# Linear attention with an FP4 feed-forward on one core: h's transpose between k's second and third chunks, one copy of q in the turn ahead, x's chain between the additions of k, x's residual loaded during the exchange

## The chip, the cores and the metric

One Trainium2 chip, of which the kernel uses one core. Times are device microseconds (us) of one execution. The engines are TensorE (PE; its weight loads are PEld), VectorE (DVE), ScalarE (ACT), GpSimd (POOL) and SyncE (SP), which here only issues DMAs. The metric is the median of the runs.

## The reference, cut to what matters

Input x is 32 x 256 tokens of width 128, float32; there are 64 heads of width 64.

```python
q = relu(x @ Wq) * 64**-0.5; k = relu(x @ Wk); v = x @ Wv     # per token: 64 heads x 64
kv  = einsum('bsid,bsjd->bsdj', k, v)        # reference's own form, per token
out = einsum('bsid,bsdj->bsij', q, kv) / (einsum('bsid,bsd->bsi', q, k.sum(axis=2)) + 1e-6)
x = layernorm(x + out.reshape(b, s, 4096) @ Wo + bo)
# feed-forward: every operand of the three products goes through fp4 (E2M1), blocks of 16
h = silu(fp4(x) @ fp4(w_gate).T) * (fp4(x) @ fp4(w_up).T)     # 128 -> 352
x = layernorm(x + fp4(h) @ fp4(w_down).T)
```

## The kernel before, in words

The 8192 tokens are 64 tiles of 128. The kernel runs 68 turns of a software pipeline, written out by hand for every engine: in turn n tile n has its projections v, k and q (`front`), tile n-1 its attention products (`attend`), tile n-2 the output projection Wo (`mid`), tile n-3 the first layer norm, the quantisation of x and gate and up (`back`), and tile n-4 the down projection and the second layer norm (`end`). Each engine executes its own list in order; semaphores alone tie them together. The lists stand in the functions `iteration` of the five blocks, and `run_tiles` calls them.

Float32 operands of the large products are split into a bf16 high and low part, and each product is three matmuls (`three`, L361 to L363). The high part is a copy by ScalarE, the low part the difference: by VectorE for v and x, by POOL for q (`q_lo`, L1068) and the output (`o_lo`, L1078).

PSUM has three slots of two banks for the chunks of v, k, q and for the out groups, in a fixed rotation (`USES`, `wait_slot`), and two banks TB0 and TB1 for everything small: transposes, the sum of k, Y, gate, up (H) and the down projection (DN).

The steps that matter here, in one turn:

- **PE** (`iteration` of the tensor block): v's four chunks, x's transpose, k's four chunks with `h_transpose` (L427) before the last, `down` (L434), q's first chunk, out group 0, `k_sum` (L445), out group 1, `xq_transpose` (L452), gate and up (L460, L461), and then the rest of q, the out groups and Wo. `k_sum` waits for VectorE's third fold of k. `down` waits for `hq_copy`.
- **ScalarE**: `k_first` (L552), then the copies `q_stay` (L564) of q into the block-diagonal operand q_bd, three per turn, with `hq_copy` (L571) between the second and the third. The argument l is the part (0 high, 1 low), a the half. Out group 0 needs all three, a fourth by POOL (`q_stay` there, L1115), and four DMAs by SP (`q_move`).
- **VectorE**: residual 1 and its statistics, `v_lo`, `x_one` (L855, which writes x1), then `k_add` 1 to 3 (L763), into which x's quantisation (x_max L862, x_lo L787, x_scale L868, x_recip L874, x_norm L830, x_top L824, x_step L889, x_round L896, x_grid L901) and the folds of k (L774) are woven, `residual_2` (L906), `q_scale` (L798), `scale_o` (L816) and h's own chain.
- **POOL**: `rstd_1`, `h_back` (L1134), `q_stay`, `x_back` (L1128), `rstd_2`, then q_lo and o_lo in alternation with `x_bias` (L1123) among them. x_bias adds the bias to x_res, which the next turn's residual 1 reads. x_back multiplies the quantised x by its scales and feeds `xq_transpose`.
- **SP**: two exchanges between the partition halves, of the output (o) and of v, each of three DMAs (`move` steps 0, 1, 2), each of which waits until its predecessor has landed; x_in and x_res are loaded between them, behind o's step 2.

Of the kernel before, what the change touches and what calls it, by code (L numbers as in the profile page):

```python
# [35 lines left out]
DH = 64  # L36
HALF = DH // 2
T = 128
# [11 lines left out]
NC = HALF // EC  # L50
G = 8
NG = S // G
# [67 lines left out]
def attention_ffn(nc, x, wq, wk, wv, wo, bo, w_gate, w_up, w_down, out):  # L120
    NT = x.shape[0] * x.shape[1] // T
    x_t = x.rearrange("b s c -> (b s) c")
# [3 lines left out]
    with ctx:  # L126
# [24 lines left out]
        x_res = sb("x_res", [T, DIM])  # L151
# [106 lines left out]
        @block.sync  # L258
        def _(sp):
            gu = gu_raw.rearrange("p (g q k) -> p g q k", g=2, k=DIM)  # L260
            sp.dma_start(x_in[:, :], x_t[0:T, :]).then_inc(s_x, 16)
            for g, w in enumerate((w_gate, w_up)):
                sp.dma_start(gu[0:WP, g], w.rearrange("(q p) k -> p q k", p=WP)).then_inc(s_fload, 16)
            for k, w in (("v", wv), ("k", wk), ("q", wq)):
                sp.dma_start(stage[k], w).then_inc(s_wload[k], 16)
            for j in range(2):
                sp.dma_start(stage["o"][j * HEADS:(j + 1) * HEADS, :],
                             wo.rearrange("(i j e) n -> j i (e n)", j=2, e=HALF)[j]).then_inc(s_wload["o"], 16)
            sp.dma_start(dn_raw, w_down).then_inc(s_dload, 16)

            sp.dma_start(bo_b[:, :], bo.partition_broadcast(P)).then_inc(s_store, 16)
            sp.wait_ge(s_xps, 1)
            sp.dma_start(x_in[:, :], x_t[T:2 * T, :]).then_inc(s_x, 16)

            osw = swap[0:64, 0:2 * S * HALF].rearrange("p (l f r) -> p l f r", l=2, f=NE)
            vsw = swap[64:128, :].rearrange("p (l e) -> p l e", l=2)
            o4 = [o[:, :].rearrange("p (l f b r) -> p l b f r", l=2, f=NE, b=2) for o in o_st]
            v4 = [v[:, :].rearrange("p (l b e) -> p l b e", l=2, b=2) for v in v_st]

            def move(blocks4, stage_, done, count, step):  # L280

                dst, src = ((stage_, blocks4[64:128, :, 0]), (blocks4[64:128, :, 0], blocks4[0:64, :, 1]),
                            (blocks4[0:64, :, 1], stage_))[step]
                if count:
                    sp.wait_ge(done, count)
                sp.dma_start(dst, src).then_inc(done, 16)

            def q_move(l, par):

                e = (1 - par) * HALF  # L290
                sp.dma_start(qbd[par * 64:par * 64 + 64, l, :, par, e:e + HALF, :].rearrange("p k e s -> p k (e s)"),
                             qnat[e * 2:e * 2 + 64, l, par].rearrange("p k e s -> p k (e s)")).then_inc(s_qbd, 16)

            def iteration(t):
                if t.attend:
                    sp.wait_ge(s_qlo, (t.n * NC))
                    q_move(1, 0)
                    q_move(1, 1)
                if t.mid:
                    groups, om = ((t.m + 1) * NG), [(t.m * 48 + 16 * i) for i in range(3)]  # L300
                    sp.wait_ge(s_ohi, groups)
                    sp.wait_ge(s_olo, groups)
                    move(o4[t.par], osw, s_oswap, om[0], 0)
                if t.front:
                    vm, chunks = [(t.n * 48 + 16 * i) for i in range(3)], ((t.n + 1) * NC)
                    sp.wait_ge(s_vhi, chunks)
                    sp.wait_ge(s_read["v"], chunks)
                    move(v4[t.par], vsw, s_vswap, vm[0], 0)
                if t.mid:
                    move(o4[t.par], osw, s_oswap, om[1], 1)  # L310
                if t.front:
                    move(v4[t.par], vsw, s_vswap, vm[1], 1)
                if t.mid:
                    move(o4[t.par], osw, s_oswap, om[2], 2)
                if t.live(-2):
                    sp.wait_ge(s_xps, t.n + 2)
                    sp.dma_start(x_in[:, :], x_t[bass.ts(t.n + 2, T), :]).then_inc(s_x, 16)
                if t.mid:
                    if t.back:
                        sp.wait_ge(s_r1, t.b + 1)  # L320
                    sp.dma_start(x_res[:, :], x_t[bass.ts(t.m, T), :]).then_inc(s_xres, 16)
                if t.front:
                    move(v4[t.par], vsw, s_vswap, vm[2], 2)
                if t.end:
                    sp.wait_ge(s_yo, t.e + 1)
                    sp.dma_start(out_t[bass.ts(t.e, T), :], y_out[:, :]).then_inc(s_store, 16)
                if t.front:
                    if t.attend:
                        sp.wait_ge(s_done["out"], ((t.o + 1) * NG))
                    else:  # L330
                        sp.wait_ge(s_clear, 2)
                    sp.wait_ge(s_qhi, ((t.n + 1) * NC))
                    q_move(0, 0)
                    q_move(0, 1)

            run_tiles(iteration)
            sp.wait_ge(s_store, 16 * (NT + 1))


        @block.tensor  # L340
        def _(pe):
# [121 lines left out]
            def iteration(t):  # L463
                project(t, "v", 0)
                project(t, "v", 1)
                if t.is_(0):
                    pe.wait_ge(s_ffnw, 1)
                project(t, "v", 2)
                project(t, "v", 3)
                x_transpose(t)  # L470
                project(t, "k", 0)
                project(t, "k", 1)
                project(t, "k", 2)
                h_transpose(t)
                project(t, "k", 3)
                if t.is_(1):
                    transpose_down_weights()
                down(t)
                project(t, "q", 0)
                out_group(t, 0)  # L480
                k_sum(t)
                out_group(t, 1)
                xq_transpose(t)
                gate_up(t)
                project(t, "q", 1)
                out_group(t, 2)
                out_group(t, 3)
                project(t, "q", 2)
                out_group(t, 4)
                out_group(t, 5)  # L490
                wo_part(t, 0)
                wo_part(t, 1)
                project(t, "q", 3)
                out_group(t, 6)
                wo_part(t, 2)
                out_group(t, 7)
                wo_part(t, 3)
                wo_part(t, 4)
# [5 lines left out]
        def _(act):  # L504
# [50 lines left out]
            def q_stay(t, l, a):  # L555
# [4 lines left out]
                else:  # L560
# [3 lines left out]
                nc.scalar.copy(qbd[rows, l, :, a, e:e + HALF, :].rearrange("p k e s -> p k (e s)"),  # L564
                               qnat[rows, l, a].rearrange("p k e s -> p k (e s)")).then_inc(s_qstay, 1)

            def hq_copy(t):
                if t.end:
                    act.wait_ge(s_hps, t.e + 1)
                    for i, (k0, kn) in enumerate(DOWN):  # L570
                        last = nc.scalar.copy(hqT[0:kn, i, :], TB1[0:kn, i * T:(i + 1) * T])  # L571
                    last.then_inc(s_hqT, 1)
# [69 lines left out]
            def iteration(t):  # L642
# [8 lines left out]
                if t.is_(0):  # L651
                    weight_o_hi()
                q_stay(t, 1, 0)
                q_stay(t, 0, 1)
                hq_copy(t)
                q_stay(t, 0, 0)
                norm_o(t, 0)
# [22 lines left out]
                norm_o(t, 6)  # L680
                q_hi(t, 3)
                norm_o(t, 7)
                o_hi(t, 6)
                o_hi(t, 7)

# [10 lines left out]
        def _(dve):  # L696
# [272 lines left out]
            def iteration(t):  # L969
# [8 lines left out]
                    weight_lo("q")  # L978
                x_one(t)
                v_lo(t, 3)  # L980
                k_add(t, 1)
                x_max(t)
                k_add(t, 2)
                x_lo(t)
                x_scale(t)
                k_add(t, 3)
                x_recip(t)
                x_norm(t)
                residual_2(t)
                x_top(t)  # L990
                k_fold(t, 0)
                x_step(t)
# [1 line left out]
                x_round(t)  # L994
                k_fold(t, 2)
                x_grid(t)
                recip(t, 0, 1)
                stats_2(t)
                q_scale(t, 0)
# [19 lines left out]
                scale_o(t, 5)  # L1019
                q_scale(t, 3)  # L1020
                h_round(t)
                recip(t, 6, 2)
                scale_o(t, 6)
                h_grid(t)
                scale_o(t, 7)
                if t.is_(0):
                    down_quantise()

# [4 lines left out]
        def _(pool):  # L1033
# [103 lines left out]
            def iteration(t):  # L1137
                rstd_1(t)
                h_back(t)
                q_stay(t)  # L1140
                x_back(t)
                rstd_2(t)
                q_lo(t, 0)
                o_lo(t, 0)
                o_lo(t, 1)
                q_lo(t, 1)
                o_lo(t, 2)
                o_lo(t, 3)
                x_bias(t)
                q_lo(t, 2)  # L1150
                o_lo(t, 4)
                o_lo(t, 5)
                q_lo(t, 3)
                o_lo(t, 6)
                o_lo(t, 7)
# [26 lines left out]
```

## Time and profile before

| | before |
|---|---|
| median of 3 runs (lowest, highest) | 2271.95 us (2269.57 to 2275.17) |
| the profiled execution | 2271.46 us |
| its span, first to last instruction | 2269.7 us |
| busy: PE / DVE / ACT / POOL | 2050.3 / 1805.8 / 1618.7 / 1690.7 us |
| share of the span | 90% / 80% / 71% / 74% |
| mean granted TensorE clock | 0.985 of full speed |
| DMA share of 16 engines | 61.9% |

A turn in the middle of the run repeats to some hundredths of a microsecond, so one turn, read closely, tells of sixty. Busy shares alone don't tell what bounds it: on an engine with an in-order list, what counts is which wait ends last at each step. In the views a start time and a duration are given; neighbouring instructions of one engine overlap by a little under 0.1 us, as the next begins while the last one drains, so the cost of an instruction in a row is the distance between two starts.

### The profile page before, as it was taken

The page shows a single profiled execution, that of the slowest core. Times are in us where ns is not written, and L with a number is a line of the kernel's source. Part 1 is how long each engine was busy: PE and PEld are TensorE (multiplying, and loading weights), DVE is VectorE, ACT ScalarE, POOL GpSimd, SP SyncE. Part 2 cuts the span into 40 slices and gives each one's busy share as a digit, 9 for nine tenths or more (in the row PEclk, how much of TensorE's full clock was granted, in tenths as well). Part 3 has the DMA queues.
Part 4 walks back from the last instruction along what each step waited for, and adds up shares of the span by engine and source line. Part 5 has one row for each costly group of instructions (what it writes and reads, how often), then busy time and mean ns, then how long its engine had stood idle before and what let it go on. Part 6 is the DMA issues. An engine that isn't in the chain of part 4 may idle for free.

```text
span 2269.7 us, 88816 instructions
## 1 busy us (share of the span) xinstructions
PE 2050.3 (90%) x37963; PEld 1961.0 (86%) x37963; DVE 1805.8 (80%) x3359; ACT 1618.7 (71%) x3210; POOL 1690.7 (74%) x2192
## 2 busy tenths in 40 slices
PE   4799999999999999999999999999999999999975
PEld 3788998898898898898899899899899889889874
DVE  6778888888888888888888887888888888888873
ACT  4667777777777777777777777777777777777761
POOL 4577787787787787787787778778778778778772
PEclk9999999999999999999999999999999999999996
DMA  6467656666656666756756766765765665665661
GB/s 194 95 133 151 139 127 146 141 130 142 148 125 139 147 132 134 156 126 133 159 124 134 153 132 129 155 133 127 152 137 127 148 141 127 143 146 126 139 130 33
DMA packets 523216, 308.32 MB, mean 136 GB/s; under 512 B 275590, under 2 KB 497734, under 8 KB 522310
## 3 DMA queue, kind: packets, MB, share of 16 engines
q1 hardware_dynamic: 522822, 302.65, 61.9%
q8 instruction: 298, 4.88, 0.9%
q14 instruction: 96, 0.79, 0.1%
HBM read 17.38 MB, written 4.19 MB: 10 GB/s over the span
## 4 chain that ended last, share of the span: by engine, by line
PE 55%; POOL 18%; issue 9%; ACT 9%; DVE 6%; DMA 2%; SPq 0%; DVEq 0%; ACTq 0%; POOLq 0%
PE ps L408 15%; PE ps L361 12%; PE ps L363 12%; PE ps L362 12%; POOL o_st L1078 8%; POOL q_nat L1068 7%; ACT q_bd L564 6%; DVE q L798 3%; PE ps L434 3%; DVE o L816 2%; ACT hqT L571 2%; POOL small L1086 2%; PE ps L445 1%; DMA x_in<-in_L_attn_x 1%; ACT ks L577 1%
## 5 line engine op out<-in xcount | busy, mean ns | idle before, releaser
L1078 POOL TENSOR_TENSOR o_st<-o,o_st 128x256 bf16<-128x256 f32 x1024 | 659.8, 679 | 5.9 <-ACT o_st L639 5.9
L1068 POOL TENSOR_TENSOR q_nat<-q,q_nat 128x512 bf16<-128x512 f32 x512 | 590.3, 1176 | 33.2 <-ACT q_nat L597 32.9
L639 ACT CAST o_st<-o 128x256 bf16<-128x256 f32 x1024 | 358.4, 403 | 214.8 <-DVE o L816 211.0
L361 PE MATMUL ps<-v_st,q_bd 128*128 128x66 bf16 x4096 | 456.3, 198 | 42.9 <-DVE o L816 37.5
L361 PEld LDWEIGHTS ps<-v_st,q_bd 128*128 128x128 bf16 x4096 | 419.7, 114 | 61.9 <-DVE o L816 56.3
L362 PE MATMUL ps<-v_st,q_bd 128*128 128x66 bf16 x4096 | 454.0, 198 | 0.0
L363 PE MATMUL ps<-v_st,q_bd 128*128 128x66 bf16 x4096 | 452.5, 197 | 0.0
L816 DVE TENSOR_TENSOR o<-ps,rec 128x512 f32<-128x512 f32 x512 | 344.5, 683 | 120.7 <-POOL o_st L1078 110.2
L362 PEld LDWEIGHTS ps<-v_st,q_bd 128*128 128x128 bf16 x4096 | 417.5, 116 | 0.2 <-issue 0.2
L363 PEld LDWEIGHTS ps<-v_st,q_bd 128*128 128x128 bf16 x4096 | 416.8, 115 | 0.0
L408 PE MATMUL ps<-w_o,o_st 128*128 128x128 bf16 x6144 | 376.9, 220 | 3.4 <-DMA o_st<-swap 3.4
L781 DVE TENSOR_TENSOR v_st<-ps,v_st 128x1024 bf16<-128x1024 f32 x256 | 312.4, 1223 | 76.9 <-ACT v_st L540 63.3
L361 PE MATMUL ps<-xT,w_q 128*128 128x128 bf16 x2048 | 357.6, 219 | 9.9 <-DVE q L798 9.7
L564 ACT COPY q_bd<-q_nat 64x2048 bf16<-64x2048 bf16 x192 | 363.5, 1893 | 3.9 <-POOL q_nat L1068 0.8
L361 PE MATMUL ps<-xT,w_v 128*128 128x128 bf16 x2048 | 350.7, 220 | 12.2 <-DVE v_st L781 6.2
L363 PE MATMUL ps<-xT,w_q 128*128 128x128 bf16 x2048 | 357.2, 219 | 0.0
L362 PE MATMUL ps<-xT,w_q 128*128 128x128 bf16 x2048 | 357.2, 219 | 0.0
L408 PEld LDWEIGHTS ps<-w_o,o_st 128*128 128x128 bf16 x6144 | 352.4, 114 | 4.4 <-DMA o_st<-swap 4.4
L361 PE MATMUL ps<-xT,w_k 128*128 128x128 bf16 x2048 | 352.0, 220 | 0.0
L362 PE MATMUL ps<-xT,w_k 128*128 128x128 bf16 x2048 | 351.9, 220 | 0.0
L363 PE MATMUL ps<-xT,w_k 128*128 128x128 bf16 x2048 | 351.8, 220 | 0.0
L362 PE MATMUL ps<-xT,w_v 128*128 128x128 bf16 x2048 | 350.6, 220 | 0.0
(129 smaller groups left out, 5334.4 us busy)
## 6 DMA issues: line engine op xcount, KB each, us to landing
q_bd<-q_nat SPq DMA_DIRECT2D x256, 256.0 KB, 3.9
swap<-v_st SPq DMA_DIRECT2D x64, 576.0 KB, 5.1
v_st<-v_st SPq DMA_DIRECT2D x64, 576.0 KB, 5.6
v_st<-swap SPq DMA_DIRECT2D x64, 576.0 KB, 5.4
swap<-o_st SPq DMA_DIRECT2D x64, 512.0 KB, 4.9
o_st<-o_st SPq DMA_DIRECT2D x64, 512.0 KB, 6.8
o_st<-swap SPq DMA_DIRECT2D x64, 512.0 KB, 5.5
x_in<-in_L_attn_x SPq DMA_DIRECT2D x64, 64.0 KB, 5.3
```

The source lines that it names most:

```text
L361: nc.tensor.matmul(dst, lhs(0), rhs(0), start=True, stop=False)
L362: nc.tensor.matmul(dst, lhs(0), rhs(1), start=False, stop=False)
L363: return nc.tensor.matmul(dst, lhs(1), rhs(0), start=False, stop=True)
L408: last = nc.tensor.matmul(Y, omat[t.par][:, lo, j // EB, :, j % EB], womat[:, lw, j, :], start=(j == 0 and k == 0), stop=(j == HALF - 1 an ...
L434: last = nc.tensor.matmul(DN, hqT[0:kn, c, :], w_dn[0:kn, c, :], start=(c == 0), stop=(c == len(DOWN) - 1))
L564: nc.scalar.copy(qbd[rows, l, :, a, e:e + HALF, :].rearrange("p k e s -> p k (e s)"), qnat[rows, l, a].rearrange("p k e s -> p k (e s)")). ...
L639: last = nc.scalar.copy(ost[1 - t.par][:, 0, :, a, g * G:(g + 1) * G, :], src[:, a])
L781: nc.vector.tensor_tensor(lo, slot_cols(("v", c)).rearrange("p e t -> p t e"), hi, ALU.subtract).then_inc(s_read["v"], 1)
L798: nc.vector.scalar_tensor_tensor(out=q32[:, c % QR, :].rearrange("p (e t) -> p e t", t=T), in0=slot_cols(("q", c)), scalar=0.0, in1=ks[:, ...
L816: nc.vector.tensor_tensor(o32[:, g % OR, :].rearrange("p (s b e) -> p s b e", b=2, e=HALF), slot_cols(("out", g))[:, :, 0:PW].rearrange("p ...
L1068: last = nc.gpsimd.tensor_tensor(qnat[:, 1, a, :, e, :], src[:, a], qnat[:, 0, a, :, e, :], ALU.subtract)
L1078: last = nc.gpsimd.tensor_tensor(lo[:, :, a], src[:, a], hi[:, :, a], ALU.subtract)
```

## The change

- PE: h's transposes go ahead of k's third chunk instead of its fourth.
- ScalarE: the copy q_stay(0, 1) is taken out of the turn in which its tile is attended and done at the end of the turn before (`q_stay_next`), once the last out group has read q_bd.
- VectorE: x_max goes ahead of k_add(1), x_scale ahead of k_add(2), x_recip behind it, x_norm ahead of k_add(3); residual_2 goes from there to behind x_grid. Near the end recip(6, 2) is split in two, with scale_o(6) between, and h_grid goes behind scale_o(7).
- SP: x_res is loaded behind v's step 0 instead of behind x_in. POOL: x_bias goes ahead of x_back.

```diff
@@ SP
                     move(v4[t.par], vsw, s_vswap, vm[0], 0)
                 if t.mid:
+                    if t.back:
+                        sp.wait_ge(s_r1, t.b + 1)
+                    sp.dma_start(x_res[:, :], x_t[bass.ts(t.m, T), :]).then_inc(s_xres, 16)
+                if t.mid:
                     move(o4[t.par], osw, s_oswap, om[1], 1)
@@
                     sp.dma_start(x_in[:, :], x_t[bass.ts(t.n + 2, T), :]).then_inc(s_x, 16)
-                if t.mid:
-                    if t.back:
-                        sp.wait_ge(s_r1, t.b + 1)
-                    sp.dma_start(x_res[:, :], x_t[bass.ts(t.m, T), :]).then_inc(s_xres, 16)
@@ PE
                 project(t, "k", 1)
+                h_transpose(t)
                 project(t, "k", 2)
-                h_transpose(t)
                 project(t, "k", 3)
@@ ScalarE
+            def q_stay_next(t):
+                if not t.front:
+                    return
+                if t.attend:
+                    act.wait_ge(s_done["out"], (t.o + 1) * NG)
+                else:
+                    act.wait_ge(s_clear, 2)
+                act.wait_ge(s_qhi, (t.n + 1) * NC)
+                nc.scalar.copy(qbd[64:128, 0, :, 1, HALF:DH, :].rearrange("p k e s -> p k (e s)"),
+                               qnat[64:128, 0, 1].rearrange("p k e s -> p k (e s)")).then_inc(s_qstay, 1)
@@
                 q_stay(t, 1, 0)
-                q_stay(t, 0, 1)
                 hq_copy(t)
@@
                 norm_o(t, 7)
+                q_stay_next(t)
                 o_hi(t, 6)
@@ VectorE
                 v_lo(t, 3)
+                x_max(t)
                 k_add(t, 1)
-                x_max(t)
+                x_scale(t)
                 k_add(t, 2)
+                x_recip(t)
                 x_lo(t)
-                x_scale(t)
+                x_norm(t)
                 k_add(t, 3)
-                x_recip(t)
-                x_norm(t)
-                residual_2(t)
                 x_top(t)
@@
                 x_grid(t)
+                residual_2(t)
                 recip(t, 0, 1)
@@
-                recip(t, 6, 2)
+                recip(t, 6, 1)
                 scale_o(t, 6)
+                recip(t, 7, 1)
+                scale_o(t, 7)
                 h_grid(t)
-                scale_o(t, 7)
@@ POOL
                 q_stay(t)
+                x_bias(t)
                 x_back(t)
@@
                 o_lo(t, 3)
-                x_bias(t)
                 q_lo(t, 2)
```

## Rows read from the trace of the kernel before

**Rows 1.** Busy time by stretch: ten turns, busy us (instructions), clock, DMA share

```profile
1043.94:1381.50 337.56, 316.19 (x5931) 303.51 (x5930) 275.78 (x521) 250.06 (x501) 260.98 (x341) 1.00 0.65 138
```

**Rows 2.** Waits of PE in the same ten turns: us, times, longest

```profile
PE ps L434 <- ACT hqT L571: 10.8, 10, 1.1
PE ps L361 <- DVE o L816: 5.3, 20, 0.4
```

**Rows 3.** Timeline of PE, the turn that begins at 1043.94: start, us, what

```profile
1053.43 0.50 PE L427 MATMUL ps<-ident,h 128*128 128x128 f32 x3
...
1056.35 0.38 PE L434 MATMUL ps<-w_dn,hqT 128*128 128x128 f32 x1 [1.08 <-ACT hqT L571]
...
1059.41 0.49 PE L445 MATMUL ps<-k_acc,both 128*128 128x128 f32 x2
```

**Rows 4.** Timeline of VectorE, the same turn

```profile
1053.44 0.28 DVE L862 TENSOR_REDUCE xsc<-x 128x8 f32<-128x128 f32 x1
1053.64 1.22 DVE L763 SCALAR_TENSOR_TENSOR k_acc<-ps,k_acc 128x1024 f32<-128x1024 f32 x1
1054.78 0.28 DVE L787 TENSOR_TENSOR xT<-ps,xT 128x128 bf16<-128x128 f32 x1
1054.97 0.16 DVE L868 TENSOR_SCALAR xsc<-xsc 128x8 f32<-128x8 f32 x1
1055.31 1.22 DVE L763 SCALAR_TENSOR_TENSOR k_acc<-ps,k_acc 128x1024 f32<-128x1024 f32 x1 [0.17 <-PE ps L363]
1056.45 0.19 DVE L874 RECIPROCAL xsc<-xsc 128x8 f32<-128x8 f32 x1
1056.68 0.29 DVE L830 SCALAR_TENSOR_TENSOR xq<-x,xsc 128x128 f32<-128x128 f32 x1
...
1057.53 0.28 DVE L824 TENSOR_TENSOR xm<-xq,consts 128x128 int32<-128x128 int32 x1
1057.73 0.69 DVE L774 TENSOR_TENSOR k_acc<-k_acc 128x512 f32<-128x512 f32 x1
...
1059.07 0.29 DVE L774 TENSOR_TENSOR k_acc<-k_acc 128x128 f32<-128x128 f32 x1
```

**Rows 5.** Timeline of ScalarE, the same turn

```profile
1051.88 3.81 ACT L564 COPY q_bd<-q_nat 64x2048 bf16<-64x2048 bf16 x2
1055.71 0.59 ACT L571 COPY hqT<-ps 128x128 f32<-128x128 f32 x3
```

**Rows 6.** Timeline of POOL, the same turn

```profile
1050.95 3.60 POOL L1115 TENSOR_TENSOR q_bd<-q_nat,consts 64x2048 bf16<-64x2048 bf16 x1 [0.65 <-DVE x L855]
1059.70 0.41 POOL L1128 TENSOR_TENSOR xq<-xq,xsc 128x128 f32<-128x128 f32 x1 [5.16 <-DVE xq L901]
...
1072.48 0.46 POOL L1123 TENSOR_TENSOR x_res<-x_res,bo_b 128x128 f32<-128x128 f32 x1
```

**Rows 7.** Timelines of VectorE and of POOL in turn 64

```profile
2198.02 0.86 DVE L855 SCALAR_TENSOR_TENSOR x<-r,mv,small 128x128 f32<-128x128 f32 x1 [3.99 <-POOL small L1086]
...
2199.24 3.53 DVE L868 TENSOR_SCALAR xsc<-xsc 128x8 f32<-128x8 f32 x1
...
2197.95 0.78 POOL L1134 TENSOR_TENSOR h<-h,hsc 128x352 f32<-128x352 f32 x1
2199.14 3.60 POOL L1115 TENSOR_TENSOR q_bd<-q_nat,consts 64x2048 bf16<-64x2048 bf16 x1 [0.41 <-DVE x L855]
```

**Rows 8.** All instructions of line 855: duration in ns, min/median/max

```profile
L855 DVE SCALAR_TENSOR_TENSOR x<-r,mv,small x64: 340/342/865, 139.1 to 2246.8; 128x128 f32<-128x128 f32 x64
```

**Rows 9.** Timeline of SP's queue, the turn from 1043.94

```profile
1051.89 0.59 SPq L286 DMA_DIRECT2D swap<-v_st  x1
```

**Rows 10.** DMA issues of that turn: count, KB, us to landing

```profile
swap<-v_st SPq DMA_DIRECT2D x1, 576.0 KB, 5.2
```

**Rows 11.** All DMAs that write x_res: us from issue to landing

```profile
DMA to landing us min/median/max: 4.0/5.4/6.5
```

**Rows 12.** Waits over the whole run: us, times, longest

```profile
PEld ps L361 <- ACT q_bd L564: 5.4, 4, 1.6
```

## The prediction

> **What bounds the kernel now.** I read four views in this order: the busy times of a stretch, the waits of TensorE, the timelines of the engines in one turn, and the end of the run. A steady turn lasts 337.56 / 10 = 33.76 us and TensorE is busy in 31.62 us of it, at full granted clock [rows 1]. So TensorE sets the pace, and what can be won lies in the 2 us per turn in which it stands still, plus whatever other engines then stop hiding. The largest single wait, 1.08 us in every turn, is the down projection waiting for ScalarE's copy of h's transpose [rows 2, 3].
>
> Why that copy is late: PE transposes h after k's third chunk, at 1053.43, but ScalarE is inside two q copies from 1051.88 to 1055.69 and gets to hqT only at 1055.71 [rows 3, 5]. The reader should see a second, hidden limit 3 us later. k_sum, the matmul that adds up k, starts at 1059.41, 0.05 us after VectorE's last fold ended (1059.07 + 0.29 = 1059.36) [rows 3, 4]. It shows no idle time because PE arrives at about the same moment. So when PE comes earlier, k_sum doesn't follow unless VectorE's chain also ends earlier. Behind k_sum, ks, the first scaling of q, x's transpose and the POOL work of the turn all hang on this moment; I take the rest of the turn to move rigidly with it. **The period changes by as much as k_sum moves against the start of v's projection.** All times below are of the turn that begins at 1043.94.
>
> **Part 1, q's copy into the turn ahead and h's transpose one chunk earlier.** Without q_stay(0,1), ScalarE ends q_stay(1,0) at 1051.88 + 3.81/2 = 1053.79, copies hqT in 0.59 to 1054.4, and does the last q copy to about 1056.3 [rows 5]. The transposes, issued before k2, are done by then. Down may start as soon as k3 ends, so its 1.08 us go; the first out group, then at about 1057.4, finds q_bd complete. The copy's 1.9 us now lie after norm_o(7), in front of o_hi(6) and o_hi(7). Those wait for scale_o(6) there for about a microsecond, so they slip by less than the copy's length and the next turn's v_hi(0) by next to nothing; ScalarE has idle time again before the next chunk of v. Cost on the path: 0 (upper bound 0.1 per turn). The k2 chunk ends later by the transposes, 0.34 to 0.50 us [rows 3].
>
> **Part 2, x's chain between the additions of k.** This decides. With residual_2 out of the way, the chain from the start of k_add(2) to the end of k_fold(2) is: k_add(2) 1.14 (1053.64 to 1054.78), x_recip 0.11 (0.19 less the 0.08 by which neighbours overlap), x_lo 0.19, x_norm 0.21 (0.29 less 0.08), k_add(3) 1.14 (1055.31 to 1056.45), x_top 0.20, and from k_fold(0) to the end of k_fold(2) 1.63 (1057.73 to 1059.36): 4.62 us [rows 4]. Today it takes 5.72, because it waits for k3 and for down. What matters is when k_add(2) starts. By PE it could at about 1053.64 + 0.36 = 1054.0.
>
> But x_scale now stands before it, where x_max was, at 1053.44. In the last turns that instruction, a tensor_scalar over 8 elements, took 3.53 us instead of 0.16 because POOL's q copy was running: it ended at 2202.77, 0.03 after POOL's (2199.14 + 3.60) [rows 4, 7]. In the steady turn POOL's copy runs from 1050.95 to 1054.55 [rows 6]. Before, x_scale came at 1054.97, safely behind it; now it falls inside. So x_scale ends at 1054.58, k_add(2) starts at 1054.50 (1054.58 if nothing overlaps), the folds end at 1054.50 + 4.62 = 1059.12, and k_sum starts at 1059.17 instead of 1059.41: **0.24 us gained per turn, not 1.08.** The reductions and additions that read PSUM aren't held by POOL (x_max took 0.28 and k_add 1.22 while the copy ran [rows 4]), so moving x_max alone is free; it fills an idle stretch before k_add(1).
>
> The Trainium skill, "SBUF — State Buffer", section "Who interferes with whom", says that VectorE's tensor_scalar in its two-port mode and GpSimd take one shared port pair as an exclusive lock for a whole instruction. By that rule, the trace agrees with 3.53 us. The same section says that it also goes the other way, the engine that issues first blocking the other; no row here shows POOL waiting for VectorE. With that half x_bias waits for the fold under way and then holds the next, which is my forecast for part 3; without it, it would hold a fold at once, which costs the same or a little less.
>
> **Part 3, x_res during the exchange and x_bias ahead of x_back.** SP issues x_res after the first v move: 1051.89 + 0.6 = 1052.5 [rows 9]. It is behind that move on the queues, which lands at 1051.89 + 5.2 = 1057.1 [rows 10]; by x_res's own median of 5.4 it lands at 1057.9, by its extremes (4.0 and 6.5) at 1056.5 or 1059.0 [rows 11]. POOL is idle there for 5.16 us [rows 6], so x_bias (0.46) runs at 1057.2 to 1058.0 plus 0.1. x_back needs it done by about 1059.5, so POOL itself loses nothing. But at just that time VectorE does x_top and the folds, which read two SBUF operands, and the one such operation that met a POOL operation was held: x_one took 0.86 us, from 2198.02, ending 0.15 after POOL's h_back (2197.95 + 0.78), against a median of 0.34 over all turns [rows 7, 8]. Held likewise, the fold chain loses up to 0.46, less some 0.1 of overlap: 0.25 if x_bias comes during k_add(3)'s last tenths, 0.36 if it comes between two folds, 0 if POOL starts before 1056.8 or has to wait until the folds are over. I take 0.33, from the likeliest landing. Then k_sum is at 1059.17 + 0.33 = 1059.50, **0.09 us per turn later than now**. The x_bias that leaves POOL's second half frees some 0.4 us there (it takes 0.46 [rows 6]), but PE's waits for scale_o, 0.53 us per turn, are those of the fourth and fifth out groups, ahead of it [rows 2], and it waits for no slot after them, so this is worth 0. SP: o move 1, y's store and v move 2 come behind or lose an x_res in front of them; the output exchange is needed 2 to 3 us after it lands, so 0. SP's wait for r1 is met at the turn's start. Splitting the last recip and putting h_grid behind scale_o(7): 0 in steady turns, since POOL takes h 5 us later.
>
> **Turns outside the steady state.** In four turns (1 to 3 and 64) the first out group waits for ScalarE's q copy, 5.4 us in all [rows 12]. Turns 1 and 2 have no x chain; I estimate that they keep 1.7 us of their share, as far as the folds allow, and that turn 3, whose x_scale is already held, loses 0.5: -1.2 us. At the end turn 64 wins 0.4 on POOL, and scale_o(6), freed from the wait for the last norm, lets the last lo parts and the exchange begin about 1.1 us sooner (an estimate; its bound is the length of two such scalings, 1.4). Together -2.7 us (bounds -5 and 0).
>
> **The sum.** 60 turns have all the parts (4 to 63). 60 x (+0.09) = +5.4, less 2.7, gives +2.7 us on the profiled execution's 2271.46 (its span 2269.7 and 1.8 around it): 2274.2. The median of the runs, 2271.95, is 0.5 above that execution; I give **2274 us**. Own range of this case: hold 0.25 to 0.41, so k_sum 0.01 to 0.17 later, 2268 to 2280.
>
> **Rivals.**
> - **A, nothing is held.** If x_scale isn't blocked and x_bias harms nobody, k_add(2) starts at 1054.0, k_sum at 1058.67, 0.74 earlier: 60 x 0.74 + 2.7 = 47 us, 2224. Against it stand the 3.53 us; for it only that this is one case of x_scale itself.
> - **B, x_scale held, x_bias not colliding.** POOL gets its turn only after the folds, or x_res lands outside them. 60 x 0.24 + 2.7 = 17 us, 2254. For it: the back-to-back VectorE chain overlaps by 0.08 at each step and may leave POOL no opening, and x_grid's result is wanted only 0.4 us later. Against: x_one was held.
> - **C, slower: full handover prices.** x_bias costs its whole 0.46 and the 0.08 of lost overlap, and x_scale ends without overlap (0.08): the folds end at 1059.12 + 0.08 + 0.54 = 1059.74, k_sum 0.38 later than now: 60 x 0.38 - 2.7 = +20, 2292. It turns into a slowdown by more than 0.3% (6.8 us) when k_sum starts after 1059.57, 0.16 later than now, that is once the hold exceeds 0.40.
> - **D, down still waits.** If h's transpose waited for POOL's h_back (over before POOL's q copy starts at 1050.95, well ahead [rows 6]) or ScalarE were late again, nothing would be won at down, but k_sum is bound elsewhere, so the total would be my forecast or worse. I see no row for it.
>
> **How the numbers follow.** Forecast 0.45, A 0.08, B 0.25, C 0.18, others (D, a late x_res in front of x_back) 0.04. 0.3% is about what a measurement of this kernel can tell from no change. Faster by more: A, B and a little of the forecast's lower edge, 0.36. Slower by more: C, others and the forecast's upper edge, 0.24. Within: 0.40. The range holds the forecast, B and C and leaves out A: 2250 to 2291.
>
> **What would show it.** Down's wait for hqT gone from PE's list (step 1). x_scale's median duration near 1.1 us, ending with POOL's q copy (step 2); 0.16 would mean A. VectorE's x_top, x_step or a fold longer by some 0.3 us while x_bias runs, and k_sum waiting for the folds for more than half a microsecond (step 3). x_bias running after x_grid means B. The forecast is wrong if k_sum isn't the moment that carries the turn, which a new wait of the out groups would show.

## The result, and the profile after

The changed kernel takes 2288.48 us (median of 5 runs, 2283.44 to 2291.99) against 2271.87 us; the ratio is 1.007, 95% interval 1.0051 to 1.0089. It is slower by 16.6 us. The profiled execution took 2289.26 us with a span of 2287.5. The page, busy time of TensorE and the granted clock in 40 slices:

```profile
PE 2078.0 (91%) x37963; PEld 1985.8 (87%) x37963; DVE 1842.8 (81%) x3423; ACT 1591.0 (70%) x3210; POOL 1712.7 (75%) x2192
PEclk9899999999999999999999999999999999999986
```

PE is busy for 28 us more with the same 37963 matmuls: it didn't only wait, it ran slower. The mean granted clock over the span is 0.965 instead of 0.985, and the slices are too coarse to show it. Cut into single turns (from the first matmul of v's projection to the next), the trace has two kinds of turn. Windows: length, busy us (instructions) of PE, PEld, DVE, ACT and POOL, granted clock, DMA share, GB/s:

```profile
1053.29:1087.00 33.71, 31.49 (x596) 30.34 (x595) 28.57 (x54) 24.71 (x51) 27.11 (x36) 1.00 0.66 141
1120.68:1155.50 34.82, 32.92 (x596) 31.24 (x595) 27.73 (x53) 24.39 (x51) 26.29 (x34) 0.95 0.62 133
1138.24:1141.65 3.41, 3.41 (x17) 2.21 (x17) 2.29 (x5) 2.80 (x7) 3.12 (x6) 0.50 0.86 183
```

The first is a quiet turn, 33.71 us against 33.76 before [rows 1]: a little *faster*. The second is 1.11 us longer, and the third line is a piece of it: a stretch of 3.41 us in which the granted clock is 0.50, that is 1.2 instead of 2.4 GHz. I call such a stretch a clock drop. There are 24 in turns 3 to 62, all starting 15.5 to 17.7 us into a turn; the kernel before has none in these turns (both kernels have longer ones in the first turns and in the last). Their turns last 34.4 to 34.9 us, some 1.05 more than a quiet one: **24 x 1.05 = 25 us**. The rest is mostly a small gain. Turns 4 to 62 together take 2012.0 us against 1993.3 before, 18.7 more, although 23 drops alone cost 24: the typical quiet turn is 0.06 us shorter, the mean one 0.1. From turn 63 on the run is 2.7 us shorter, and before turn 4 it is 1.8 longer, one drop included.

Down's wait for hqT, 1.08 us in each turn of before [rows 2, 3], is gone. In its place stands another one; waits of PE in ten turns from 1038 on:

```profile
PE ps L445 <- DVE k_acc L785: 11.7, 10, 1.2
PE ps L460 <- ACT xqT L598: 4.7, 9, 0.5
PE ps L361 <- DVE o L827: 3.5, 14, 0.4
```

k_sum now waits 1.17 us for the folds. VectorE in the quiet turn, to be laid beside [rows 4] (add 9.35 to the times there):

```profile
1062.84 1.09 DVE L879 TENSOR_SCALAR xsc<-xsc 128x8 f32<-128x8 f32 x1
1063.84 1.21 DVE L774 SCALAR_TENSOR_TENSOR k_acc<-ps,k_acc 128x1024 f32<-128x1024 f32 x1
...
1065.44 1.21 DVE L774 SCALAR_TENSOR_TENSOR k_acc<-ps,k_acc 128x1024 f32<-128x1024 f32 x1
1066.58 0.28 DVE L835 TENSOR_TENSOR xm<-xq,consts 128x128 int32<-128x128 int32 x1
1066.77 0.68 DVE L785 TENSOR_TENSOR k_acc<-k_acc 128x512 f32<-128x512 f32 x1
1067.38 0.54 DVE L900 SCALAR_TENSOR_TENSOR xm<-xm,consts 128x128 f32<-128x128 f32 x1
...
1068.37 0.28 DVE L785 TENSOR_TENSOR k_acc<-k_acc 128x128 f32<-128x128 f32 x1
```

POOL in the same turn, beside [rows 6]:

```profile
1060.30 3.60 POOL L1127 TENSOR_TENSOR q_bd<-q_nat,consts 64x2048 bf16<-64x2048 bf16 x1 [0.61 <-DVE x L866]
1066.82 0.94 POOL L1135 TENSOR_TENSOR x_res<-x_res,bo_b 128x128 f32<-128x128 f32 x1 [2.92 <-DMA x_res<-in_L_attn_x]
```

Two holds are there. x_scale (L879) takes 1.09 us instead of 0.16 and ends at 1063.93, 0.03 after POOL's q copy (1060.30 + 3.60). And x_bias meets the folds: POOL is ready at 1066.82, but its instruction lasts 0.94 instead of 0.46 us, because k_fold(0) is running until 1067.45; then it runs to 1067.76, and x_step, dispatched at 1067.38, ends only at 1067.92, 0.26 late. So each engine waited for the other once. In the 58 turns from 4 to 61 it isn't always x_step that is held: by the trace it is in 41 turns, a fold in 10 and x_round in one, each time by 0.26 us or a little more. In the other six turns nothing is held and k_sum starts 0.26 us earlier.

PE at the same place, first the quiet turn, then the long one:

```profile
1068.71 0.38 PE L445 MATMUL ps<-k_acc,both 128*128 128x128 f32 x1 [1.17 <-DVE k_acc L785]
...
1136.09 0.49 PE L445 MATMUL ps<-k_acc,both 128*128 128x128 f32 x2 [1.21 <-DVE k_acc L785]
...
1138.05 1.33 PE L460 MATMUL ps<-w_gu,xqT 128*128 128x352 f32 x2 [0.53 <-ACT xqT L598]
1139.18 1.38 PE L461 MATMUL ps<-w_gu,xqT 128*128 128x352 f32 x2
```

k_sum starts at 15.42 of its turn (1068.71 - 1053.29), against 15.47 before: that is the 0.05 us that quiet turns win. In the long turn the clock falls 2.15 us after k_sum began, behind a wait of 1.21, one out group, one transpose and a wait of 0.53. Gate and up, of 352 columns each, then take 1.33 and 1.38 us; in the kernel before they took 0.83 and 0.76.

### The profile page after: what moved, and what is told of

Read it like the earlier page. It is cut to its first block, busy times and chain, and to the rows that moved or that the text cites. A ratio compares the mean times of both kernels' runs of the same rounds, so it can differ in the third digit from the quotient of the medians.

```text
span 2287.5 us, 88816 instructions
## 1 busy us (share of the span) xinstructions
PE 2078.0 (91%) x37963; PEld 1985.8 (87%) x37963; DVE 1842.8 (81%) x3423; ACT 1591.0 (70%) x3210; POOL 1712.7 (75%) x2192
## 4 chain that ended last, share of the span: by engine, by line
PE 57%; DVE 22%; POOL 12%; issue 5%; ACT 2%; DMA 2%; SPq 0%; DVEq 0%; POOLq 0%; ACTq 0%
PE ps L408 15%; PE ps L361 13%; PE ps L363 13%; PE ps L362 12%; DVE k_acc L774 10%; POOL o_st L1090 5%; POOL q_nat L1080 5%; DVE k_acc L785 3%; DVE q L809 2%; DVE o L827 2%; PE ps L460 2%; PE ps L445 1%; PE ps L461 1%; DMA x_in<-in_L_attn_x 1%; DVE xm L900 1%
## 5 line engine op out<-in xcount | busy, mean ns | idle before, releaser
L650 ACT CAST o_st<-o 128x256 bf16<-128x256 f32 x1024 | 349.5, 403 | 109.3 <-DVE o L827 104.5
L361 PE MATMUL ps<-xT,w_q 128*128 128x128 bf16 x2048 | 370.6, 224 | 9.7 <-DVE q L809 9.7
L362 PE MATMUL ps<-xT,w_q 128*128 128x128 bf16 x2048 | 369.1, 223 | 0.0
L363 PE MATMUL ps<-xT,w_q 128*128 128x128 bf16 x2048 | 368.0, 223 | 0.0
L361 PE MATMUL ps<-xT,w_v 128*128 128x128 bf16 x2048 | 355.1, 222 | 12.3 <-DVE v_st L792 6.4
L362 PE MATMUL ps<-xT,w_v 128*128 128x128 bf16 x2048 | 355.0, 221 | 0.0
L363 PE MATMUL ps<-xT,w_v 128*128 128x128 bf16 x2048 | 354.9, 221 | 0.0
```

The lines of the kernel that those rows point to most:

```text
L361: nc.tensor.matmul(dst, lhs(0), rhs(0), start=True, stop=False)
L362: nc.tensor.matmul(dst, lhs(0), rhs(1), start=False, stop=False)
L363: return nc.tensor.matmul(dst, lhs(1), rhs(0), start=False, stop=True)
L650: last = nc.scalar.copy(ost[1 - t.par][:, 0, :, a, g * G:(g + 1) * G, :], src[:, a])
```

## The experiments

Eight kernels ran beside the two. In the table the quiet turn is the typical one without a clock drop; k_sum's start is counted from the turn's start; both are read off the traces like the times above. The wait is PE's, in ten turns, divided by ten; the drops are stretches at 1.2 GHz in turns 3 to 62 of the profiled execution. Each ratio is to runs of the kernel before that were made beside it, with medians of 2272.5 us for e1 to e4 and 2270.2 for e5 to e8.

| kernel | median us | ratio to before (95%) | quiet turn | k_sum at | wait before k_sum | drops |
|---|---|---|---|---|---|---|
| before | 2271.9 | | 33.76 | 15.47 | 0 | 0 |
| after | 2288.5 | 1.007 (1.0051 to 1.0089) | 33.71 | 15.41 | 1.17 | 24 |
| e1_scale_behind | 2252.9 | 0.9914 (0.9897 to 0.993) | 33.44 | 15.16 | 0.96 | 5 |
| e2_bias_back | 2260.1 | 0.9948 (0.9933 to 0.9963) | 33.45 | 15.15 | 0.93 | 7 |
| e3_both | 2233.2 | 0.983 (0.9815 to 0.9844) | 33.18 | 14.90 | 0.70 | 0 |
| e4_fill | 2259.2 | 0.9942 (0.9927 to 0.9957) | 33.70 | 15.42 | 0.23 | 0 |
| e5_pe_act_only | 2253.5 | 0.9929 (0.9906 to 0.9953) | 33.40 | 15.10 | 0.90 | 6 |
| e6_vector_only | 2258.8 | 0.9951 (0.9936 to 0.9966) | 33.60 | 15.32 | 0 | 0 |
| e7_xres_only | 2284.4 | 1.0062 (1.0047 to 1.0077) | 34.02 | 15.74 | 0.25 | 0 |
| e8_xlo_ahead | 2229.0 | 0.9819 (0.9803 to 0.9835) | 33.12 | 14.84 | 0.63 | 0 |

### Is it the clock? PE kept busy in its wait

```diff
                 if t.front:
-                    pe.wait_ge(s_tree, (t.n + 1) * 3)
...
+                    if t.back and t.more:
+                        for i in range(16):
+                            nc.tensor.matmul(TB0[:, 0:T], wmat["k"][:, 0, i, :], xT[t.par][:, 0, :],
+                                             start=True, stop=True)
+                    pe.wait_ge(s_tree, (t.n + 1) * 3)
                     nc.tensor.matmul(TB0[:, 0:T], both[:, :], k_acc[:, 0:T], start=True, stop=True)
```

> The changed kernel with 16 more matmuls (128x128, bf16, 0.9 us in all) on PE in front of its wait for the folds, in turns 3 to 62; their result is overwritten by k_sum and nothing waits for them. They fit into PE's wait of 1.17 us. Theory 1: the stretches at 1.2 GHz inside the steady turns vanish although every other engine does what it did, all turns last 33.7 us, 2265 us. Theory 2: the long turns stay and the time is 2288 us; if the extra matmuls lengthen the turn instead, more than 2288.

It took 2259.2 us. The timeline of PE in one turn:

```profile
1089.15 1.06 PE L446 MATMUL ps<-xT,w_k 128*128 128x128 bf16 x16
1090.54 0.49 PE L448 MATMUL ps<-k_acc,both 128*128 128x128 f32 x2 [0.32 <-DVE k_acc L788]
```

The wait before k_sum in ten turns (us, times, longest):

```profile
PE ps L448 <- DVE k_acc L788: 2.3, 7, 0.3
```

1600 us in the middle of the run, first this kernel, then the changed one (columns as above):

```profile
400.00:2000.00 1600.00, 1536.64 (x28936) 1481.48 (x28934) 1346.49 (x2522) 1172.23 (x2369) 1253.11 (x1612) 1.00 0.65 139
```

```profile
400.00:2000.00 1600.00, 1502.20 (x27773) 1438.56 (x27771) 1319.72 (x2486) 1151.00 (x2342) 1239.29 (x1592) 0.98 0.64 137
```

The clock is 1.00 throughout instead of 0.98, and no turn from 4 to 62 lasts over 34.01 us. VectorE and POOL do what they did: x_scale takes 1.13 us in the median, as in the changed kernel, x_bias again holds x_step or a fold, and k_sum starts at the same 15.42. So 960 useless matmuls take 29 us off. Theory 1 stands: **what makes the change slower than before is the clock, and the clock no longer falls when PE has work in its wait before k_sum.** What this run doesn't separate is the idleness itself from the work that follows it, one out group of 66-column matmuls, a transpose and another wait: whether the drop needs them too isn't shown.

### Is k_sum what carries the turn, and do the two holds set it?

x_scale behind k_add(2) again (it then comes after POOL's q copy):

```diff
                 k_add(t, 1)
-                x_scale(t)
                 k_add(t, 2)
-                x_recip(t)
+                x_scale(t)
                 x_lo(t)
+                x_recip(t)
                 x_norm(t)
```

> The change, with x_scale behind k_add(2) again (and x_recip behind x_lo). Theory 1 (x_scale is held by POOL's q copy, and a long wait of PE before k_sum makes the granted clock fall): x_scale takes 0.16 instead of 1.13 us, k_add(2) starts at 10.0 of the turn instead of 10.55, k_sum at about 15.05 with x_bias still holding a fold, 0.36 earlier than in the changed kernel, PE's wait there falls from 1.17 to about 0.85, a quiet turn lasts 33.35 us, and the stretches at 1.2 GHz become rarer or vanish: 2244 us, up to 2265 if half of them stay. Theory 2 (the long turns have another cause, in the second half of the turn): turn lengths of 34.8 us stay as frequent as in the changed kernel and only the quiet turns get shorter, 2267 us.

x_res and x_bias in their old places, everything else as changed:

```diff
                     move(v4[t.par], vsw, s_vswap, vm[0], 0)
...
-                    sp.dma_start(x_res[:, :], x_t[bass.ts(t.m, T), :]).then_inc(s_xres, 16)
...
                     sp.dma_start(x_in[:, :], x_t[bass.ts(t.n + 2, T), :]).then_inc(s_x, 16)
...
+                    sp.dma_start(x_res[:, :], x_t[bass.ts(t.m, T), :]).then_inc(s_xres, 16)
...
                 q_stay(t)
-                x_bias(t)
                 x_back(t)
...
                 o_lo(t, 3)
+                x_bias(t)
```

> The change, with the load of x_res and x_bias back in their old places. Theory 1: no fold is held, x_step takes 0.28 instead of 0.54 us, the folds end 0.26 earlier, k_sum at 15.15, a quiet turn of 33.45 us; with few clock drops 2253 us, with as many as in the changed kernel 2275. Theory 2: as many long turns, 2275 us. If x_bias is not what lengthens x_step, quiet turns stay at 33.71.

And both of these edits at once:

> The change with both undone: x_scale behind k_add(2), x_res and x_bias in their old places. Theory 1: neither hold, k_sum at 14.65 to 14.7 of the turn instead of 15.47 in the kernel before, a quiet turn of 33.0 us, PE's wait before k_sum some 0.5 us, no clock drops: 2224 us, the time worked out for rival A. Theory 2: long turns remain, 2240 to 2250 us.

Each edit alone takes 0.26 to 0.27 us off the quiet turn, both together 0.53, and each time k_sum moves by nearly as much: from 15.41 to 15.16, 15.15 and 14.90. The two holds add up, and the turn follows k_sum. With both away, 2233.2 us, the waits of PE in ten turns are

```profile
PE ps L445 <- DVE k_acc L785: 7.0, 10, 0.7
PE ps L460 <- ACT xqT L598: 5.2, 10, 0.5
PE ps L361 <- DVE o L827: 5.1, 18, 0.4
```

and all instructions of x_scale (ns, min/median/max):

```profile
L879 DVE TENSOR_SCALAR xsc<-xsc x64: 160/161/3528, 143.2 to 2210.4; 128x8 f32<-128x8 f32 x64
```

against, in the changed kernel,

```profile
L879 DVE TENSOR_SCALAR xsc<-xsc x64: 171/1127/3528, 142.4 to 2267.4; 128x8 f32<-128x8 f32 x64
```

The three came out 7 to 9 us above what was expected (2244, 2253 and 2224), for two reasons. 5 and 7 drops were left in the first two. And in e1 and e3 the chain is 0.2 us longer than I had summed: x_scale, which now stands in it, adds 0.07, and x_norm, which needs x_recip's result and stands right behind it, starts 0.23 after it in e3 instead of 0.11; in e2, where x_lo stands between them, k_sum came at 15.15 as expected. With a wait of 0.9 to 1.0 us in each turn the drops are rare in these runs, with 0.7 there are none.

### Each part alone on the kernel before

PE's and ScalarE's part (h_transpose ahead of k's third chunk, q_stay_next):

> The kernel before with the PE and ScalarE parts of the change alone (h's transpose between k's second and third chunks, one copy of q in the turn ahead). Theory (k_sum carries the turn, bound by VectorE's chain): down starts at 11.2 of the turn instead of 12.4; the chain from k_add(2) at 10.03 no longer waits for down, so the folds end at about 15.03 and k_sum starts at 15.08 instead of 15.47: quiet turns of 33.38 us, 2246 us, some us more if PE's wait of 0.85 us before k_sum still brings a few clock drops. Rival (the parts belong together, and without VectorE's new order nothing is won): 2265 to 2272 us.

The waits of PE in ten turns:

```profile
PE ps L445 <- DVE k_acc L785: 9.0, 10, 0.9
PE ps L361 <- DVE o L827: 5.4, 20, 0.4
PE ps L460 <- ACT xqT L598: 5.2, 10, 0.5
```

2253.5 us; down's wait is gone, k_sum comes 0.37 earlier, and six drops cost some 6 us in the profiled execution, the slowest (the runs spread from 2249.2 to 2260.9). This part wins by itself.

VectorE's order alone:

> The kernel before with VectorE's new order alone. Theory: x_scale takes 1.13 us, held by POOL's q copy, k_add(2) starts at 10.55, the folds end at 15.1 to 15.2; PE still waits for hqT until 12.4 and reaches k_sum at 15.3, so it hardly waits there: quiet turns of 33.6 us, no clock drops inside them, 2264 us. If the stall of x_scale by itself made the turn longer: 2280 us or more.

The waits of PE in ten turns:

```profile
PE ps L434 <- ACT hqT L571: 10.8, 10, 1.1
```

All of x_scale there (ns, min/median/max):

```profile
L868 DVE TENSOR_SCALAR xsc<-xsc x64: 171/1133/3530, 142.9 to 2237.8; 128x8 f32<-128x8 f32 x64
```

2258.8 us. x_scale is held for 1 us in every turn, and yet the turn is 0.16 us shorter, because here the folds no longer wait for down, and PE reaches k_sum at 15.32 only. Its end, from turn 63 on, is 3.6 us shorter than before. I put that down to the split of the last recip, 1.1 to 1.5 in my sum, but this run has the new order of x's chain as well, and none separates the two. The stall isn't bad in itself; it only keeps the other part from paying.

The load of x_res during the exchange and x_bias ahead of x_back, alone:

> The kernel before with the load of x_res during the exchange and x_bias ahead of x_back alone. Theory: x_bias meets the folds and holds one of x_norm, x_top, x_step or a fold by 0.26 us, k_sum at 15.73, turns 0.26 us longer, 2287 us, and more if the extra wait of PE brings clock drops. Rival (x_bias finds POOL idle and costs nothing, its 0.46 us are won in POOL's second half): 2270 us.

The timelines of VectorE and of POOL in one turn:

```profile
1029.43 0.68 DVE L774 TENSOR_TENSOR k_acc<-k_acc 128x512 f32<-128x512 f32 x1
1030.03 0.55 DVE L889 SCALAR_TENSOR_TENSOR xm<-xm,consts 128x128 f32<-128x128 f32 x1
...
1029.98 0.46 POOL L1123 TENSOR_TENSOR x_res<-x_res,bo_b 128x128 f32<-128x128 f32 x1 [3.73 <-DMA x_res<-in_L_attn_x]
```

The waits of PE in ten turns:

```profile
PE ps L434 <- ACT hqT L571: 10.8, 10, 1.1
PE ps L460 <- ACT xqT L587: 5.2, 10, 0.5
PE ps L361 <- DVE o L816: 5.0, 18, 0.4
PE ps L445 <- DVE k_acc L774: 2.5, 10, 0.3
```

2284.4 us, 14 more than the 2270.2 before: in this turn x_step ends 0.26 late, and k_sum starts at 15.74. Over the 58 turns from 4 to 61 x_step is held in 26, x_top, x_grid or a fold in 31, by the same amount. This part alone is a loss in every turn, for an instruction of 0.46 us that was hidden where it stood. PE waits longer per turn here than in the changed kernel (1.08 + 0.25 + 0.5 and the out groups, 2.35 us against 1.99), but the 1.08 and the 0.25 stand apart, with q's first chunk and an out group between them, and there is not one drop in turns 3 to 62.

### A version that beats both

The version without holds, with x_lo, which reads PSUM, in the gap ahead of k_add(2):

```diff
                 k_add(t, 1)
+                x_lo(t)
                 k_add(t, 2)
                 x_scale(t)
-                x_lo(t)
                 x_recip(t)
```

> A version meant to beat both: the change with x_res, x_bias and x_scale back, and x_lo (which reads PSUM and isn't held by POOL) ahead of k_add(2), where VectorE waits 0.33 us for k's third chunk. Theory: x_lo's 0.20 us leave the chain, k_sum at 14.70 of the turn instead of 14.90, quiet turns of 32.98 us, no clock drops, 12 us less than the version with x_lo behind k_add(2), which took 2233: 2221 us. If PE has become the limit, the same 2233.

2229.0 us, 1.8% below the kernel before. Against the version without holds the times don't settle it (ratios to before of 0.9819 and 0.983, with overlapping intervals); the typical turn is 0.06 us shorter. k_sum moved by 0.06 only instead of 0.20: x_recip now waits for x_scale directly, so most of x_lo's place stays empty.

## Why the prediction was right or wrong

The forecast said a little slower, and the kernel is slower; that the direction agrees is luck. What the sum priced came out as a small gain, and what made the kernel slower isn't in the sum. The time's place in the range (2250 to 2291) doesn't mean that the reasons held either. By its steps:

- **Part 1 was right.** Down's wait is gone, the copy moved into the turn ahead costs nothing that shows, and in e5, which has this part alone, the turn is shorter by as much as k_sum is earlier (0.36 and 0.37).
- **x_scale's hold was right in place and size:** median 1.127 us (1.1 forecast), k_add(2) at 10.55 of the turn (10.56). Undoing it is worth 0.27 us per turn.
- **x_bias's hold was right in place, a little large in size:** 0.26 instead of 0.33 us. In e7, where it stands alone, k_sum is later by 0.27. POOL waits for a running fold too, which no row of before showed: x_bias took 0.94 us instead of 0.46. The Trainium skill, "SBUF — State Buffer", section "Who interferes with whom", says that the order of issue decides which of the two engines blocks the other; the trace agrees with these 0.94 us.
- **The sum of the chain was 0.08 us long:** k_sum without x_bias's hold is at 15.15 (e2) where I had 1059.17 - 1043.94 = 15.23. With the 0.07 of the hold, k_sum comes 0.06 earlier than before instead of 0.09 later. Over 60 turns that is -3.6 us instead of +5.4. Without drops the changed kernel would take about 2289 - 25 = 2264 us, an estimate, and e4, which has none, took 2259; my 2274 was too high for that part.
- **The step that failed is the first one:** "at full granted clock". This was true of the kernel before (1.00 [rows 1]), but I took it as given for the changed one and priced PE's wait in front of k_sum as time that moves nothing. I had written down that PE's wait would move from down to k_sum and grow beyond half a microsecond, but not that there it is followed by one out group, a transpose and another 0.5 us of waiting. The 25 us of clock drops are in none of the cases. Rival C's time (2292) is near, its mechanism isn't there: it needs k_sum at 15.85, and the typical turn has it at 15.41, the latest one at 15.71.
- **Rival A, "nothing is held"**, isn't what happened. Its nearest version, e3, took 2233.2 us instead of 2224, with k_sum at 14.90 instead of 14.73.
- The ends of the run: I had -1.5 for the last turns and -1.2 for the first; measured -2.7 from turn 63 on and +1.8 up to turn 4, where the clock, which hasn't settled before turn 4, also differs.

The five runs of the changed kernel point the same way: spans of 2281.7, 2282.9, 2286.7, 2287.5 and 2290.2 us have mean clocks of 0.968, 0.967, 0.966, 0.965 and 0.963. The longer an execution, the lower its mean clock, as it would be if the number of drops varied from one to the next; only one of the five has a trace in which they can be counted. The runs of the kernel before lie closer together (2269.57 to 2275.17).

What stays open: why the drop comes in about every second or third turn and not in each, and whether a wait of 1.2 us followed by dense work would do it too. The length of the wait alone doesn't decide it. In seven turns of the changed kernel (4, 39, 41, 45, 53, 54 and 62) nothing is held by x_bias and PE waits 0.9 to 0.95 us before k_sum; four of them have a drop, while e1, e2 and e5, with the same wait in nearly every turn, have 5 to 7 in 60. The one test here with the longer total of waits in separate pieces (e7) has none.

## What to carry to other kernels

When a wait is taken away on the busiest engine, look for the point where it meets the rest again and ask who ends last there; the gain is what that one allows. It can be lost again by moving small instructions of the engine that ends last under a long POOL instruction. Count the idle time that gathers in one place, not only its sum, and read the granted clock turn by turn: here 1.17 us of TensorE in one place cost 25 us of clock, and 1.08 + 0.25 us in two places (e7) cost none. An operation of half a microsecond that is hidden where it stands isn't free where its engine is idle, if instructions of another engine are held while it runs.

## What the runs showed of the hardware

- The granted clock can fall to 1.2 GHz for 3.41 us in the middle of a stream that is 93% busy, behind a wait of 1.2 us and another of 0.5; with 16 dummy matmuls (0.9 us) in that wait, turns 3 to 62 had no drop instead of 24.
- A tensor_scalar over 8 elements per partition took 1.13 us instead of 0.16 while a POOL instruction ran, and ended 0.03 after it; a scalar_tensor_tensor with both operands in SBUF ended 0.16 after POOL's. x_max, a reduction, and k_add, an addition from PSUM, ran beside the same POOL instruction at their usual 0.28 and 1.2 us. POOL, in turn, waited some 0.5 us for a fold with both operands in SBUF.
